# Local attention tiled by query blocks of 64 of two heads, with values as one whole product per pair of heads

### Which function is being tuned?

```python
DIM = 128
DEPTH = 2
HEADS = 8
DIM_HEAD = 64
WINDOW = 64
...
def local_attention(q, k, v):
    b, h, n, d = q.shape
    w = n // WINDOW
    bq = q.reshape(b, h, w, WINDOW, d) * QK_SCALE
    ...
    bk, bv = (look_around(bk), look_around(bv))      # each block of 64 sees itself and the block before it
    ...
    sim = jnp.einsum('bhwid,bhwjd->bhwij', bq, bk)
    ...
    mask = (i < j) | (i > j + WINDOW) | (j == -1)
    sim = jnp.where(mask, -jnp.finfo(sim.dtype).max, sim)
    attn = jax.nn.softmax(sim, axis=-1)
    out = jnp.einsum('bhwij,bhwjd->bhwid', attn, bv)
    return out.reshape(b, h, n, d)
...
o = local_attention(q, k, v)
o = o.transpose(0, 2, 1, 3).reshape(b, n, INNER)
x = x + o @ wo
```

### What was edited?

A unit is now a block of 64 queries with all eight heads, held as four pairs; still 32 units in a layer. The two heads of a pair lie in the two halves of the partitions: one head's scores (64 queries by 128 keys) in partitions 0 to 63, the other's in 64 to 127, each a product of 64 x 64 weights with 128 columns. The probabilities of a pair are one 128 x 128 block, so a unit has four transposes. VectorE multiplies the probabilities with the reciprocal sums before they are transposed. Values of a pair are one product: the 128 keys by the pair's 128 value columns as weights, the transposed probabilities as 128 moving columns. The result is already transposed; its two diagonal quarters are wanted, and ScalarE copies the upper, VectorE the lower one. Even units need keys that straddle two tiles, so the DMA queue makes a shifted copy of the values in one of three buffers, and GpSimd's copies of them go away. The copy of the transposed probabilities is whole and goes to ScalarE for even and VectorE for odd units.

```diff
+RUNS = TOKENS // WINDOW
+SHIFTED = 3
...
 def local_sync
+            sp.wait_ge(k.sem("lf_kept"), ll * TILES + t + 1)
+            if t >= SHIFTED:
+                sp.wait_ge(k.sem("lf_values"), ll * RUNS + 2 * (t - SHIFTED) + 1)
+            way = t % SHIFTED
+            for to, tile in ((0, t), (WINDOW, t + 1)):
+                sp.dma_start(b["shifted"][to:to + WINDOW, way, :], b["v"][WINDOW - to:P - to, tile, :])\
+                    .then_inc(k.sem(f"lf_early{way}"), 16)
...
 def local_pe
         def scores(u):
...
-            for pair in range(2):
-                score(pair, 0, 0, P, P)
-                o = score(pair, 1, 0, P - WINDOW, SEEN)
-                score(pair, 0, P, P - WINDOW, WINDOW).then_inc(k.sem("lf_scores"), 1)
+            for c in range(PAIRS):
+                for h in range(2):
+                    rows = slice(h * HDL, (h + 1) * HDL)
+                    o = pe.matmul(k.ps[rows, u % 2, c * P:(c + 1) * P], b["qT"][rows, c, u * WINDOW:(u + 1) * WINDOW],
+                                  b["kT"][rows, c, P + (u - 1) * WINDOW:P + (u + 1) * WINDOW], start=True, stop=True)
             o.then_inc(k.sem("lf_scores"), 1)
...
         def turn_probs(u):
-            for pair in range(2):
-                heads = b["p"][:, u % 2, 2 * pair:2 * pair + 2, :].rearrange("p h c -> p (h c)")
-                for c, first in enumerate((P, 0, 2 * SEEN - P)):
-                    o = pe.transpose(k.ps[:, 4 + pair, c * P:(c + 1) * P], heads[:, first:first + P], k.ident[:, :])
+            pe.wait_ge(k.sem("lf_normed"), unit + u + 1)
+            if u >= 2:
+                pe.wait_ge(k.sem(COPIED[u % 2]), (unit + u) // 2)
+            for c in range(PAIRS):
+                o = pe.transpose(k.ps[:, 2 + u % 2, c * P:(c + 1) * P], b["p"][:, u % 2, c, :], k.ident[:, :])
...
         def values(u):
-            for pair in range(2):
-                both = 2 * (u % 2) + pair
-                pe.matmul(k.ps[:, 6, both * P:(both + 1) * P], b["pT"][:, u % 2, 3 * pair, :], b["early"][:, t % 2, both, :],
-                          start=True, stop=True)
-                for h in range(2):
-                    head = 2 * both + h
-                    o = pe.matmul(k.ps[:, 6, head * HDL:(head + 1) * HDL], b["pT"][:, u % 2, 3 * pair + 1 + h, :],
-                                  b["v"][:, t + 1, head * HDL:(head + 1) * HDL], start=False, stop=True, skip_group_check=True)
+            keys = b["v"][:, t + 1, :] if half else b["shifted"][:, t % SHIFTED, :]
+            for c in range(PAIRS):
+                o = pe.matmul(k.ps[:, 4 + half, c * P:(c + 1) * P], keys[:, c * P:(c + 1) * P], b["pT"][:, half, c, :],
+                              start=True, stop=True)
...
-        for u in range(2 * TILES):
+        for u in range(RUNS):
             turn_probs(u)
-            if u + 2 < 2 * TILES:
+            if u + 2 < RUNS:
                 scores(u + 2)
-            if u % 2 == 0 and u:
-                turn_out(u // 2 - 1)
-            values(u)
-            if u % 2 == 0 and u:
+            if u:
+                values(u - 1)
+            if u % 2 and u > 1:
                 project_out(u // 2 - 1)
...
 def local_act
         exps(0)
-        for u in range(2 * TILES):
-            if u + 1 < 2 * TILES:
+        for u in range(RUNS):
+            if u > 1:
+                out_copy(u - 2)
+            if u + 1 < RUNS:
                 exps(u + 1)
...
+            if u % 2 == 0:
+                copy(u)
...
 def local_dve
-    v.memset(b["early"], 0.0)
...
+        def norm(u):
+            total = b["sum"][:, u % 2, :]
+            v.wait_ge(k.sem("lf_probs"), unit + u + 1)
             v.reciprocal(total, total)
             v.drain()
+            v.tensor_tensor(b["p"][:, u % 2, :, :], b["p"][:, u % 2, :, :], bc(total, P), ALU.mult).then_inc(k.sem("lf_normed"), 1)
...
         maxima(0)
         maxima(1)
-        for u in range(2 * TILES):
-            copy(u)
-            if u + 2 < 2 * TILES:
+        for u in range(RUNS):
+            norm(u)
+            if u > 1:
+                out_copy(u - 2)
+            if u + 2 < RUNS:
                 maxima(u + 2)
             if u % 2:
-                if u > 1:
-                    add(u // 2 - 1)
-                out(u // 2)
+                copy(u)
+            elif u >= 4:
+                add(u // 2 - 2)
```

More of the change, by code:

```diff
@@ L2021 @@
 CH = -(-HID // P)
-SEEN = WINDOW + P
+RUNS = TOKENS // WINDOW
+SHIFTED = 3
 HALF = DIM // 2
 TURN_HOME = (6, 7, 4, 5)
+COPIED = ("lf_probs_copied_act", "lf_probs_copied_dve")
 def local_layout(k):
@@ L2038, in local_layout @@
     b["b2"] = a.take(P)
-    b["mask"] = a.take(2, 2, SEEN)
+    b["mask"] = a.take(2, P)
     b["move"] = a.take(2, P)
@@ L2045, in local_layout @@
     b["v"] = a.take(1 + TILES, INNER)
-    b["early"] = a.take(2, PAIRS, P)
+    b["shifted"] = a.take(SHIFTED, INNER)
     temp = a.at
@@ L2054, in local_layout @@
     a.reset(temp)
[L2055 to L2060, removed]
+    b["s"] = a.take(2, PAIRS, P)
+    b["p"] = a.take(2, PAIRS, P)
+    b["pT"] = a.take(2, PAIRS, P)
+    b["negmax"], b["sum"] = a.take(2, PAIRS), a.take(2, PAIRS)
     b["oT"] = a.take(2, INNER)
@@ L2149, in local_pe @@
         pe.wait_ge(k.sem("lf_ffn_weights"), 80 * (ll + 1))
+        unit = ll * RUNS
         def scores(u):
-            t, half = divmod(u, 2)
             if u >= 2:
[L2154 to L2160, removed]
@@ L2162, in scores @@
-            for pair in range(2):
-                score(pair, 0, 0, P, P)
-                o = score(pair, 1, 0, P - WINDOW, SEEN)
-                score(pair, 0, P, P - WINDOW, WINDOW).then_inc(k.sem("lf_scores"), 1)
+                pe.wait_ge(k.sem("lf_maxima"), unit + u - 1)
+            for c in range(PAIRS):
[3 more added lines that the diff above has]
+                                  b["kT"][rows, c, P + (u - 1) * WINDOW:P + (u + 1) * WINDOW], start=True, stop=True)
@@ L2196, in values @@
-            o.then_inc(k.sem("lf_values"), 1)
[L2198 to L2201, removed]
-            for c in range(PAIRS):
[L2203 to L2209, removed]
+            t, half = divmod(u, 2)
@@ new lines, in values @@
+            pe.wait_ge(k.sem(COPIED[half]), (unit + u) // 2 + 1)
+            if half == 0:
+                way = t % SHIFTED
+                pe.wait_ge(k.sem(f"lf_early{way}"), 32 * (ll * len(range(way, TILES, SHIFTED)) + t // SHIFTED + 1))
+            if u >= 2:
+                pe.wait_ge(k.sem("lf_out_copied"), unit + u - 1)
+                pe.wait_ge(k.sem("lf_out_low"), unit + u - 1)
+            keys = b["v"][:, t + 1, :] if half else b["shifted"][:, t % SHIFTED, :]
+            for c in range(PAIRS):
+                o = pe.matmul(k.ps[:, 4 + half, c * P:(c + 1) * P], keys[:, c * P:(c + 1) * P], b["pT"][:, half, c, :],
+                              start=True, stop=True)
@@ L2210, in project_out @@
+            o.then_inc(k.sem("lf_values"), 1)
+        def project_out(t):
+            pe.wait_ge(k.sem("lf_out_copied"), unit + 2 * t + 2)
+            pe.wait_ge(k.sem("lf_out_low"), unit + 2 * t + 2)
+            if t >= 2:
+                pe.wait_ge(k.sem("lf_added"), tile + t - 1)
+            for c in range(PAIRS):
+                o = pe.matmul(k.ps[:, 6 + t % 2, 0:P], b["oT"][:, t % 2, c * P:(c + 1) * P], b["wo"][:, c, :],
                               start=(c == 0), stop=(c == PAIRS - 1))
@@ L2214, in local_pe @@
         scores(1)
-        for u in range(2 * TILES):
+        for u in range(RUNS):
             turn_probs(u)
-            if u + 2 < 2 * TILES:
+            if u + 2 < RUNS:
                 scores(u + 2)
-            if u % 2 == 0 and u:
-                turn_out(u // 2 - 1)
-            values(u)
-            if u % 2 == 0 and u:
+            if u:
+                values(u - 1)
+            if u % 2 and u > 1:
                 project_out(u // 2 - 1)
-        turn_out(TILES - 1)
+        values(RUNS - 1)
         project_out(TILES - 1)
@@ L2322, in exps @@
-            o.then_inc(k.sem("lf_probs"), 1)
-        def out_copy(t):
-            a.wait_ge(k.sem("lf_out_turned"), tile + t + 1)
+            a.wait_ge(k.sem("lf_maxima"), unit + u + 1)
+            if u >= 2:
+                a.wait_ge(k.sem("lf_probs_turned"), unit + u - 1)
+            for c in range(PAIRS):
+                o = a.activation(b["p"][:, u % 2, c, :], b["s"][:, u % 2, c, :], ACT.Exp, scale=-1.0,
+                                 bias=b["negmax"][:, u % 2, c:c + 1], accum_out=b["sum"][:, u % 2, c:c + 1])
@@ L2326, in out_copy, with copy @@
+            o.then_inc(k.sem("lf_probs"), 1)
+        def copy(u):
+            a.wait_ge(k.sem("lf_probs_turned"), unit + u + 1)
+            if u >= 2:
+                a.wait_ge(k.sem("lf_values"), unit + u - 1)
+            a.activation(b["pT"][:, u % 2, :, :].rearrange("p c r -> p (c r)"), k.ps[:, 2 + u % 2, :], ACT.Copy)\
+                .then_inc(k.sem(COPIED[0]), 1)
+        def out_copy(u):
+            t, half = divmod(u, 2)
```

(62 more changed lines are left out.)

### What does the profiler show before the change?

The page is one execution under the profiler, slowest core; times in us unless marked ns, Lnnn a source line. Parts: engine busy times, 40 slices in busy tenths (PEclk is TensorE's granted clock), DMA queues, the critical chain, the costliest instruction groups (busy, mean ns, idle before and its releaser), DMA issues.

```text
span 3982.4 us, 54357 instructions
## 1 busy us (share of the span) xinstructions
PE 3153.1 (79%) x18272; PEld 2043.9 (51%) x18272; DVE 2194.5 (55%) x5910; ACT 1586.4 (40%) x3901; POOL 292.9 (7%) x480
## 2 busy tenths in 40 slices
PE   4699999557977969997897796483529379899699
PEld 4444445536945944434684694482329334444344
DVE  1376765257557555766755754246434455566545
ACT  2466665235635623554554562021112112255322
POOL 2100000110000000000000000302030300011000
PEclk8899999778999988998898897696669689899699
DMA  4200000420000000000000001361017225000044
GB/s 147 89 1 1 1 1 1 131 86 2 10 20 2 10 16 1 1 1 30 4 8 20 2 9 56 112 181 62 3 72 210 60 69 122 23 1 1 3 103 111
DMA packets 105731, 177.38 MB, mean 45 GB/s; under 512 B 30336, under 2 KB 76288, under 8 KB 100864
## 3 DMA queue, kind: packets, MB, share of 16 engines
q1 hardware_dynamic: 96992, 156.70, 14.0%
q0 software_dynamic: 7424, 16.86, 1.4%
q10 hardware_dynamic: 1056, 0.52, 0.0%
HBM read 149.05 MB, written 20.53 MB: 43 GB/s over the span
## 4 chain that ended last, share of the span: by engine, by line
PE 67%; DVE 15%; POOL 4%; DMA 4%; issue 4%; ACT 3%; DVEq 2%; SPq 0%; ACTq 0%; POOLq 0%
PE ps L1588 6%; PE ps L936 5%; PE ps L1331 3%; PE ps L633 3%; PE ps L2158 3%; PE ps L645 3%; PE ps L658 3%; PE ps L950 3%; PE ps L964 3%; PE ps L1599 3%; PE ps L2194 3%; PE ps L2190 2%; POOL slots_in L333 2%; POOL arena L339 2%; PE ps L2176 2%
## 5 line engine op out<-in xcount | busy, mean ns | idle before, releaser
L950 PE MATMUL ps<-arena 32*128 32x512 f32 (+3 forms) x1024 | 328.5, 580 | 10.4 <-ACT arena L1068 10.2
L936 PE MATMUL ps<-arena 32*128 32x512 f32 (+3 forms) x1024 | 328.0, 594 | 10.0 <-DVE arena L1119 4.9
L1068 ACT ACTIVATE arena<-ps 128x512 f32<-128x512 f32 (+3 forms) x384 | 199.1, 549 | 275.1 <-DVE ps L1155 138.3
L2319 ACT ACTIVATE arena<-arena 128x192 f32<-128x192 f32 x512 | 226.4, 443 | 137.9 <-DVE arena L2452 137.9
L1588 PE MATMUL ps<-xT,arena 128*128 128x512 f32 x544 | 255.1, 592 | 1.4 <-ACT arena L233 1.4
L763 DVE TENSOR_REDUCE arena<-ps 128x2 f32<-128x1024 f32 x128 | 156.8, 1225 | 124.9 <-PE ps L633 124.6
L2134 PE MATMUL ps<-ident,arena 128*128 128x128 f32 x1024 | 145.8, 301 | 92.2 <-DVE arena L2438 88.4
L2134 PEld LDWEIGHTS ps<-ident,arena 128*128 128x128 f32 x1024 | 133.5, 210 | 138.1 <-DVE arena L2438 137.8
L2452 DVE CUSTOM_DVE_ANT_0 arena<-ps,arena 128x192 f32<-128x192 f32 x512 | 152.4, 354 | 88.6 <-PE ps L2158 69.1
L936 PEld LDWEIGHTS ps<-arena 32*128 32x128 f32 x1024 | 146.1, 197 | 106.5 <-DVE arena L1122 61.3
L2124 PE MATMUL ps<-arena,xT 128*128 128x512 f32 x384 | 182.2, 617 | 12.6 <-DMA arena<-in_lf_scales 7.9
(11 more groups left out here) (308 smaller groups left out, 6899.8 us busy)
## 6 DMA issues: line engine op xcount, KB each, us to landing
arena<-in_l_w SPq DMA_DIRECT2D x80, 512.0 KB, 4.2
arena<-gates_dram SPq DMA_DIRECT2D x64, 512.0 KB, 6.5
arena<-in_l_w SPq DMA_DIRECT2D x48, 514.0 KB, 4.5
arena<-slots_in SPq DMA_DIRECT2D x32, 256.0 KB, 3.1
arena<-in_l_w SPq DMA_DIRECT2D x34, 192.0 KB, 2.4
slots_out<-arena SPq DMA_DIRECT2D x20, 260.0 KB, 5.7
arena<-arena SPq DMA_DIRECT2D x68, 64.0 KB, 2.1
slots_in<-arena POOLq DMA_DIRECT2D x16, 256.0 KB, 10.6
```

The source lines that it names most:

```text
L936: pe.matmul(k.ps[:, MAX_BANKS[mm % len(MAX_BANKS)], 0:cols], b["q"][group(j), g, bt * SEQ + t * P:bt * SEQ + (t + 1) * P], b["k"][group(j) ...
L950: o = pe.matmul(k.ps[:, bank, first:SEQ], b["k"][group(j), g, bt * SEQ + t * P:bt * SEQ + (t + 1) * P], b["q2"][group(j), it % 2, first:SE ...
L1068: a.activation(to[:, first:SEQ], k.ps[:, bank, first:SEQ], ACT.Exp).then_inc(k.sem("fa_exp"), 1)
L2319: o = a.activation(b["p"][:, u % 2, h, :], b["s"][:, u % 2, h, :], ACT.Exp, scale=-1.0, bias=b["negmax"][:, u % 2, h:h + 1], accum_out=b[" ...
```

### How fast was the old version?

| what | value |
|---|---|
| median of 3 runs | 3983.21 us (3978.34 to 3993.75) |
| profiled execution, its own time | 3984.15 us |
| profiled execution, span | 3982.4 us |
| busy over the span: TensorE, VectorE, ScalarE, GpSimd | 79%, 55%, 40%, 7% |
| one attention stage, 987 to 1104 us (117.00 us): TensorE, VectorE, ScalarE busy | 114.20, 64.05, 73.64 us |
| granted TensorE clock in that stretch | 1.00 |
| the projection and rotation stage, 1205 to 1270 us (65.00 us): TensorE, VectorE busy | 48.29, 61.05 us |
| granted TensorE clock in that stretch | 0.97 |

### Faster or slower?

About level: a run takes 0.26% less time than it did.

| | before | changed |
|---|---|---|
| median of 20 runs each | 3988.36 us | 3977.36 us |
| range | 3978.34 to 3995.04 us | 3963.97 to 3989.9 us |
| profiled span | 3982.4 us | 3972.0 us |

The ratio is 0.9974, with a 95% interval of 0.9965 to 0.9984. The change makes the kernel about 11 us faster, which is clear of noise and within half a per cent. The forecast was 4003 us, slower by 0.5% than the 3983.21 us it started from.

A forecast was written before the change was run, and what follows sets the result against it. The prediction took a ring through VectorE, without overlap, as the bound: 4.13 us a unit against 3.93, plus 26 us over 128 units, minus 7 at tails and memset, net plus 19, 4003 us; 8 in 10 between 3965 and 4070.

The forecast's parts named there:

- the ring: Steady attention units: norm, transposes, scores, maxima and copy or add follow one another without overlap, 4.08 us, 4.13 with the clock.
- 26 us more in the steady part: Attention stages: each unit takes 0.20 us longer than the 3.93 us before, charged to 128 units.
- 7 us at the ends: Stage tails lose output transposes and a product, about 1.5 us in each of four stages, and a memset goes.
- TensorE's own work: Attention units: with fewer transposes and value products, TensorE needs an estimated 2.9 us a unit.
- the 64x64 quadrants run one after another: Scores in the attention units: the opposite risk, 0.8 us more a unit, about 4100 us; no separate chance given.
- a clock under full: Steady attention units: a clock a little under full, as in the projection stage, raises 4.08 to 4.13 us.
- the end of a stage: Tail of each attention stage: about 1.5 us shorter without output transposes and the product of 0.692 us.
- The way that the prediction held for the strongest against it: Attention scores: quadrants overlap fully, first maximum after 1.0 us, unit 3.9 us, about 3970 us; no separate chance given.
- that side case: Fully overlapping quadrants in the attention scores, with shorter tails: about 3970 us; no separate chance given.

### Why was the prediction wrong: the ring was right, its ends were not?

The main cause of the outcome: the change takes TensorE from 98.0 busy us in 98 to 76.9, but its order of issue chains the norm (VectorE's multiply with the reciprocal sums), transposes, scores, maxima and copy or add into a ring that takes 4.09 us a unit where TensorE alone took 3.93. The steady part so costs 16.8 us more; the ends of the four stages and what stands next to them give back 27.6 us, and 11 us remain as gain. With only the scores issued ahead of the transposes, the same instructions took 3821.83 us instead of 3977.36: the order of issue hid 155 us.

The forecast was 26 us more in the steady part less 7 us at the ends, a kernel 19 us slower. The traces have 16.8 more and 27.6 less. The cost of the steady part was put too high and the saving at the ends far too low, and the two together turned the sign.

- The prediction said that TensorE would stop being the bound and that a ring through VectorE would take its place. Right: the transposes wait 120.9 us for the norm and the maxima 213.5 us for the scores in the whole execution. With the scores issued first, the maxima no longer wait for them, and the transposes wait for the norm 0.4 us in 60, at a unit of 2.95 us; the prediction had put TensorE's own work at 2.9.
- It put the ring at 4.08 us before an allowance for the clock. Right: two units in the trace are 4.27 and 3.88 us. That it is right to the hundredth is luck, as scores to the first maximum took 1.25 us instead of 1.2, and the transposes with their gap 0.58 instead of 0.63. Its risk that the 64x64 quadrants run one after another did not come; with the two heads' products in turn the block took 1.51 us instead of 1.02, and the kernel 4056.19 us. The Trainium skill states in "TensorEngine Tiling (Array Packing)", Key Properties, that different tiles can load weights and multiply in parallel; the trace agrees, with 1.02 against 1.51 us.
- It added 0.05 us a unit for a clock under full. Wrong: the granted clock was 1.00 through the steady part, with TensorE busy 78% of it.
- It charged the steady difference to all 128 units, 26 us. Wrong: only 26 of a stage's 32 units run at the steady pace, and there the difference was 16.8 us.
- The step that failed most was the end of a stage, put at 1.5 us shorter. It was 3.6 to 4.4 us shorter, 15.6 us in four stages. The output's multiply and transposes gave 2.0 us in the first stage; the way from the last scores to the last transposes went from 7.0 to 5.3 us besides, as in it, so the reading (no run tried it), the ring has neither scores nor maxima. A ring that is priced with all its terms must be priced again where terms drop out.
- It left the start of a stage out, the first scores up to those of the sixth unit. Both kernels begin a stage with the clock at 1.00 and lose it 4.8 to 5.9 us later, behind a pause of TensorE. The kernel before is bound by TensorE from there on and pays in full: with unused matmuls added ahead of the stage, this stretch took 16.6 us where the clock then stayed at 1.00, and 22.2 us where it was 0.69. The changed kernel is bound by a ring of which TensorE is only a part, and pays less: from its own starts, 20.98 us with 13.66 us at the lower clock and 18.46 us with 3.42, it loses about 0.25 us for each us at the lower clock, and the kernel before about 0.44 (22.39 us with 13.65, 19.38 us with 6.83). Its four starts were 6.1 us shorter in all. That is not a merit at full clock: by the same estimate its start would take 17.6 us there, 1 us more than the 16.6. And the lower clock happened to last 34.1 us in its four stages against 44.4 in the kernel before, which accounts for some 4 of the 6.1 us, again by estimate. The Trainium skill says in "TensorE: Matmul & The Clock Gate", What's actually happening, that the throttled state is the default and activity releases it. The trace agrees in part: the clock came back while TensorE was busy for all of the 13.65 us at the lower clock, but behind the same pause of 2.4 us it fell in two stages and stayed at 1.00 in two others of the kernel with the added matmuls.
- It did not look beyond the last add. The products that follow it ran at a clock of 0.67 in the kernel before, where TensorE had been busy for 2.84 of the 5.40 us ahead of them, and at 1.00 in the changed one (second stage):

```profile
1410.00:1414.00 4.00, 3.53 (x8) 1.62 (x7) 0.29 (x1) 0.55 (x1) 0.29 (x1) 0.67 0.00 0
```

```profile
1402.80:1406.00 3.20, 2.78 (x8) 1.44 (x8) 0.27 (x1) 0.60 (x1) 0.29 (x1) 1.00 0.00 0
```

  (Stretch, busy times, granted clock, DMA; the kernel before, then the changed one.) The way to the next layer norm was shorter in three of four stages, 3.7 us in all; in the first it was 0.9 us longer, as VectorE's statistics stood 6.31 us until a signal from GpSimd. The stretch with the dropped memset, which ran twice, was 2.2 us shorter; the prediction had allowed 1 us.

The way that the prediction held for the strongest against it, quadrants quick enough for a unit of 3.9 us and a time of 3970 us, is not what happened: scores to the first maximum took 1.25 us, as before. The total was nearer to that side case than to the forecast, by chance.

What stays open: why the clock falls behind the pause in some stages and not in others, and how much of the start's 6.1 us would stay over many executions, as the profile is one execution of each. The end of a stage is firmer: it took 10.4 us in all four stages of the changed kernel, with and without matmuls added ahead of the stage, and 13.9 to 15.2 us in the eight of the kernel before.

### What carries over to other kernels?

When a change relieves the full engine, write down for every engine the order in which it issues, and follow one unit around: if an engine's queue puts work for unit u+2 behind work for unit u that waits for another engine, and the other engine's next work waits for that in turn, the two form a ring, and the unit costs the sum of its terms however idle the engines are. Look first for an order that opens the ring; here one swapped pair of calls was worth fourteen times the change itself (155 against 11 us). Then price the first and the last units by themselves, as steady-state arithmetic is wrong at both ends of a stage of 32 units.

### What did the runs show of the hardware that was not expected?

- Eight float32 products of 64x64 weights with 128 columns take 1.02 us when two diagonal quadrants alternate and 1.51 us in turn: a factor of 1.5, not 2. TensorE stood idle for 0.17 us ahead of each block, and again ahead of the 128x128 products that follow it.
- A VectorE multiply of 128x512 float32 from SBUF took 693 ns, as long as one that reads PSUM (692 ns).
- TensorE can be at full clock when a stage begins and lose it within 6 us: with matmuls added ahead of the stage the clock was 1.00 from 940 us until 970.45, 3.95 us after the first scores, of which TensorE was busy 1.99; then it was 1.2 GHz for 13.65 us, though TensorE was busy for 13.20 of them. In the third and fourth stage, busy for 2.00 of the first 4.00 us, it stayed at 1.00.
